# Flamingo block on one Trainium2 core: exponentials and moments reordered in the first stage, second products of the experts one unit later, bias product and gate rewritten in the second attention

## The chip, the cores and the metric

The kernel runs on one core of a Trainium2 chip. Its five engines run side by side and meet only at semaphores: TensorE (PE, with its weight loads, PEld, as a row of their own), VectorE (DVE), ScalarE (ACT), GpSimd (POOL), and SyncE (SP), whose queue starts most of the DMAs. The metric is the device time of one execution in microseconds.

## The reference, cut to what matters

Two layers, each an attention and a feed-forward part, over x of 32 sequences x 112 tokens x 256 and a context of 32 x 375 x 256. The kernel has one stage for each of the four lines.

```python
x = x + tanh(g_xattn[0]) * L0_xattn(layernorm(x), ctx)   # 16 heads of 16, softmax over 375, projection
x = x + tanh(g_ffn[0])   * L0_ffn(layernorm(x))          # top 2 of 8 experts, capacity 1120, gelu(a) * b
x = x + tanh(g_xattn[1]) * L1_xattn(layernorm(x), ctx)   # two directions and a gate, below
x = x + tanh(g_ffn[1])   * L1_ffn(layernorm(x))          # 8 of 4096 experts by product keys

# L1_xattn
c2s = softmax((q_c @ k_s.T) / 16) @ v_s                  # tokens look at the context
s2c = interp(softmax((q_s @ k_c.T) / 16) @ v_c)          # context looks at tokens, resampled 375 -> 112
gate = sigmoid(concat(c2s, s2c) @ Wg.T + bg)
return gate * c2s + (1 - gate) * s2c

# layernorm
(x - mean) / sqrt(var + 1e-5)
```

All products are in fp32.

## The kernel before

The stages are four functions that run one after the other with a barrier between them: `attend` (32 tiles, one sequence each), `experts` (40 units of 224 rows, five for each expert), `cross` (32 tiles) and `retrieve` (14 pairs of 128 rows, untouched by the change). Nothing schedules the work: each engine has a hand-written `step`, and `pipeline` calls it once for each step n with the tiles n - lag. Each piece stands behind an `if` of its own, and the order of these blocks is the order in which the engine executes them. An engine that waits for a semaphore holds back everything written behind that wait.

**attend.** In step n, PE projects tile n-1, computes row scores of tile n-2 (`rows_scores`, four parts) and column scores of tile n-3 (`column_scores`, three parts), weights the values of tile n-4 and routes tile n-5 to the experts. Row and column scores share four PSUM banks, `pSE`. So they alternate: DVE takes the maxima of a part of row scores (L391), ACT takes the exponentials of a part of column scores (L319), and each must be done before PE may write the other kind. The order on PE is row part 0, column part 0 (L512, L516), the last weighted values (L531), the query projection (L590), row part 1 (L501), key projection (L544), transposes of the routed tile (L603, which wait for DVE L452), column part 1. On ACT a step opens with `inverse_root` (L311, L312: Ln, then Exp) for the tile that is normalised (`norm`), the same for the routed tile (`route`), and then `exponent(score, 0)`. On DVE a step holds the routed tile's moments (L386, L387), then the block `late` (L427 to L442: 13 small instructions on slots and gates of the tile before), and behind it the moments of the tile that is normalised.

**experts.** For each unit PE transposes the rows (L773), computes the first products (L794, 16 matmuls into four banks), ACT applies Gelu (L736), DVE multiplies (L758) into `hT`, and PE computes the second products (L781). A step is: transposes of unit n, second products of unit n-2, first products of unit n-1. DVE has the copy of the second products (L752) ahead of the multiplications.

**cross.** PE computes the scores of the token direction (L1102, 375 columns) and of the context direction in three parts of 125 rows x 112 columns (L1109), each followed by a product of a row of ones with the row `dr` (L1110), which adds a bias. The normalisation's inverse root is on ACT (L977, L978). The gate is ACT's exp(-z) (L981), and on DVE 1 + e (L1023), a reciprocal (L1024), a product (L1025) and a sum (L1026) before the last multiply-add (L1029). GpSimd gathers the experts' rows (L936).

Of the kernel before, what the change touches and what calls it, by code (L numbers as in the profile page):

```python
# [17 lines left out]
ACT = mybir.ActivationFunctionType  # L18
# [4 lines left out]
KT = 3  # L23
# [93 lines left out]
def attend(nc, x, ctxT, wq, wk, wv, wp, bp, wg, gates, consts, x1_d, disp_d, slot_d, gate_d):  # L117
# [4 lines left out]
    with ctx:  # L122
# [178 lines left out]
        def _(act):  # L301
# [75 lines left out]
        def _(v):  # L377
# [23 lines left out]
            def step(norm, proj, top, score, out, route, late):  # L401
# [41 lines left out]
                if norm:  # L443
                    b, s, r = norm.b, norm.slot(2), norm.round(2)
                    moments(x_in[s], 16 * (r + 1), xt[:, s, :], stats[:, :], mv[:, s], stat_a)
# [211 lines left out]
def experts(nc, w1, w2, consts, disp_d, eout_d):  # L657
# [3 lines left out]
    with ctx:  # L661
# [79 lines left out]
        def _(v):  # L741
            def step(turn, up, down):
# [5 lines left out]
                if down:  # L748
                    s = down.slot(2)
                    v.wait_ge(y_ps, down.b + 1)  # L750
                    free(v, y_out[s], 16 * down.round(2))
                    v.tensor_copy(y[:, s].rearrange("p t d -> p (t d)"), pY[s][0:T, :]).then_inc(y_done, 1)  # L752
                if up:
                    s = up.slot(2)
                    for j in range(FT):
                        v.wait_ge(g_done, up.b * FT + j + 1)
                        free(v, y_ps, up.b - 1)
                        v.tensor_tensor(hT[:, s, j, :], act_g[:, j % 2, :], pH[j][:, CH:2 * CH], ALU.mult).then_inc(h_done, 1)  # L758

# [3 lines left out]
        def _(pe):  # L763
            pe.wait_ge(id_in, 16)

            def step(turn, up, down):
# [8 lines left out]
                if down:  # L775
                    s, ws = down.slot(2), down.place // PER
                    pe.wait_ge(h_done, (down.b + 1) * FT)
                    free(pe, y_done, down.b - 1)
                    for t in range(RT):
                        for j in range(FT):  # L780
                            mm = pe.matmul(pY[s][0:T, t * D:(t + 1) * D], hT[:, s, j, t * T:(t + 1) * T], w2_s[:, ws, j, :],  # L781
                                           start=j == 0, stop=j == FT - 1)
                    mm.then_inc(y_ps, 1)
                if up:
# [4 lines left out]
                    for j in range(FT):  # L789
# [6 lines left out]
                        mm.then_inc(h_ps, 1)  # L796

# [855 lines left out]
```

## Time and profile before

| | us |
|---|---|
| median of three runs | 2974.81 (2969.07 to 2974.97) |
| the profiled execution | 2975.55 |
| its span, first to last instruction | 2973.5 |
| `attend` | 0 to 887 |
| `experts` | 887 to 1333 |
| `cross` | 1333 to 1812 |
| `retrieve` | 1812 to 2973.5 |

Over the span PE is busy for 2651.3 us (89%), its weight loads for 2085.4 (70%), DVE 1770.3 (60%), ACT 805.5 (27%), POOL 185.5 (6%). A matmul's end is modelled, and an fp32 matmul of the program is two records or more in the trace. The shares are averages over four stages that have different limits. So each stage is read by one of its steady steps: what each engine does in it, in order of time, and where PE, which has most to do in all of them, waits.

### The profile page before, as it was taken

How to read it: one execution, taken by the hardware profiler on the slowest of the kernel's cores; microseconds unless marked ns; L12 is line 12 of the kernel's file. 1: busy time of each engine (PE TensorE's matmuls, PEld its weight loads, DVE VectorE, ACT ScalarE, POOL GpSimd, SP SyncE). 2: the span in 40 equal slices, each digit the busy share in tenths (PEclk: the TensorE clock that was granted, in tenths of full speed). 3: DMA queues.
4: the chain of work that ended last, by engine and by line, in shares of the span. 5: the costliest groups of instructions: out<-in, count | busy, mean ns of one | idle time of the engine just before them, and what ended most of it. 6: DMA issues, size and time to landing. Idle time of an engine off the chain costs nothing. (4 is left out here: it accounts for less than half of the span.)

```text
span 2973.5 us, 69207 instructions
## 1 busy us (share of the span) xinstructions
PE 2651.3 (89%) x27334; PEld 2085.4 (70%) x27334; DVE 1770.3 (60%) x5391; ACT 805.5 (27%) x1844; POOL 185.5 (6%) x224
## 2 busy tenths in 40 slices
PE   7888887788849999977999995889999999999999
PEld 4555555555538888866888884668888787878887
DVE  3555555555532222223888883697777777777783
ACT  3333333333321111112333331422222222222210
POOL 1011011110110000001111100000000000000000
PEclk9999999998969999998999996999999999999999
DMA  5122112221113222214333324000000000000000
GB/s 182 36 41 39 37 32 40 40 40 36 28 38 98 65 65 85 64 41 115 90 93 89 96 68 167 12 2 12 13 12 13 13 13 13 13 13 6 5 16 12
DMA packets 112563, 140.68 MB, mean 47 GB/s; under 512 B 25957, under 2 KB 101810, under 8 KB 111010
## 3 DMA queue, kind: packets, MB, share of 16 engines
q1 hardware_dynamic: 101922, 103.65, 12.8%
q0 software_dynamic: 10368, 33.04, 3.7%
q8 instruction: 214, 3.51, 0.5%
q14 instruction: 59, 0.48, 0.1%
HBM read 99.89 MB, written 36.76 MB: 46 GB/s over the span
## 5 line engine op out<-in xcount | busy, mean ns | idle before, releaser
L1515 PE MATMUL dbank<-g,u_s 128*128 128x256 f32 x1792 | 418.4, 388 | 22.6 <-DVE g L1480 11.4
L391 DVE TENSOR_REDUCE mx<-bankse 112x4 f32<-112x1500 f32 x128 | 220.2, 1721 | 326.5 <-PE bankse L501 326.5
L1531 PE MATMUL dbank<-xnT_d,dT 128*128 128x256 f32 x1792 | 408.5, 381 | 4.5 <-ACT g L1328 4.5
L1515 PEld LDWEIGHTS dbank<-g,u_s 128*128 128x128 f32 x1792 | 341.8, 194 | 91.9 <-issue 34.6
L1531 PEld LDWEIGHTS dbank<-xnT_d,dT 128*128 128x128 f32 x1792 | 342.2, 191 | 56.8 <-ACT g L1328 6.5
L1328 ACT ACTIVATE g<-dbank 128x512 f32<-128x512 f32 x224 | 133.4, 596 | 525.4 <-PE dbank L1531 525.3
L794 PE MATMUL ebank<-rowsT,w_s 128*128 128x224 f32 x1280 | 251.0, 355 | 0.1
L794 PEld LDWEIGHTS ebank<-rowsT,w_s 128*128 128x128 f32 x1280 | 244.0, 191 | 3.3 <-issue 0.4
L501 PE MATMUL bankse<-kT,qm 32*112 32x375 f32 x1024 | 132.2, 589 | 101.6 <-ACT probs L319 97.6
L1480 DVE TENSOR_TENSOR g<-wbank,g 128x512 f32<-128x512 f32 x224 | 144.2, 686 | 98.9 <-PE wbank L1551 93.1
L319 ACT ACTIVATE probs<-bankse 125x1792 f32<-125x1792 f32 x96 | 159.7, 1663 | 154.7 <-PE bankse L516 154.7
L758 DVE TENSOR_TENSOR hT<-act_g,ebank 128x224 f32<-128x224 f32 x160 | 62.0, 388 | 184.6 <-ACT act_g L736 184.6
L1551 PEld LDWEIGHTS wbank<-hotw,hotp 64*128 64x128 bf16 x10752 | 141.9, 92 | 41.5 <-issue 33.3
L781 PE MATMUL ebank<-w_s,hT 128*112 128x256 f32 x640 | 148.3, 385 | 20.3 <-DVE hT L758 20.3
L736 ACT ACTIVATE act_g<-ebank 128x224 f32<-128x224 f32 x160 | 57.2, 358 | 374.9 <-PE ebank L794 374.9
L1551 PE MATMUL wbank<-hotw,hotp 64*128 64x32 bf16 x10752 | 152.9, 173 | 6.2 <-DVE hotp L1395 3.0
L781 PEld LDWEIGHTS ebank<-w_s,hT 128*112 128x112 f32 x640 | 110.0, 177 | 50.8 <-DVE hT L758 26.7
L1395 DVE TENSOR_TENSOR hotp<-iotab,pc 128x2048 bf16<-128x2048 bf16 x112 | 136.5, 1219 | 0.0
L501 PEld LDWEIGHTS bankse<-kT,qm 32*112 32x112 f32 x1024 | 41.6, 189 | 131.2 <-ACT probs L319 93.0
L544 PE MATMUL bank<-ct,wk_s 128*128 128x375 f32 x256 | 126.0, 626 | 0.0
L1569 PE MATMUL dbank<-cw,xnT_d 128*128 128x512 f32 x224 | 117.8, 650 | 3.0 <-ACT sim L1364 2.0
L752 DVE COPY y<-ebank 112x512 f32<-112x512 f32 x40 | 27.7, 692 | 132.8 <-PE ebank L781 132.8
(242 smaller groups left out, 4022.1 us busy)
## 6 DMA issues: line engine op xcount, KB each, us to landing
ct<-in_ctxT SPq DMA_DIRECT2D x32, 375.0 KB, 3.3
ct_c<-in_ctxT SPq DMA_DIRECT2D x32, 375.0 KB, 3.2
cn<-in_ctx SPq DMA_DIRECT2D x32, 375.0 KB
disp_d<-zeros POOLq DMA_DIRECT2D x8, 1120.0 KB, 16.6
rows<-disp_d SPq DMA_DIRECT2D x40, 224.0 KB, 2.6
eout_d<-y POOLq DMA_DIRECT2D x40, 224.0 KB, 2.7
w_s<-in_w SPq DMA_DIRECT2D x8, 1024.0 KB, 5.7
x_d<-x SPq DMA_DIRECT2D x64, 112.0 KB, 6.3
```

Source lines behind the costliest of these rows:

```text
L319: act.activation(probs[:, s, t, :, :], pSE[0:KP, :, 0:4 * T], ACT.Exp, scale=SCALE0).then_inc(e_done, 1)
L391: v.reduce_max(mx[:, :, k], pSE[0:T, :, 0:M], axis=X_AXIS).then_inc(s_max, 1)
L501: mm = pe.matmul(pSE[0:T, r, 0:M], qm[g, s, m, e, :], kT[g, s, m, :], start=True, stop=True)
L544: mm = pe.matmul(pKV[m][:, 0:M], wk_s[:, h, m * 128:(m + 1) * 128], ct[:, s, h, :], start=h == 0, stop=h == DH - 1)
L781: mm = pe.matmul(pY[s][0:T, t * D:(t + 1) * D], hT[:, s, j, t * T:(t + 1) * T], w2_s[:, ws, j, :], start=j == 0, stop=j == FT - 1)
L794: mm = pe.matmul(pH[j][:, g * CH:(g + 1) * CH], w1_s[:, ws, h, col:col + 128], rowsT[:, s, h, :], start=h == 0, stop=h == DH - 1)
L1328: act.activation(g[:, d.slot(2), c:c + 2, :].rearrange("p c t -> p (c t)"), bD[u][:, 0:4 * P], ACT.Gelu).then_inc(g_done, 1)
L1395: v.tensor_tensor(hotp[:, n % 2].rearrange("p t (c d) -> p t c d", d=2), iotab[:, :].rearrange("p (c d) -> p c d", d=2).unsqueeze(1).broad ...
L1480: ins = v.tensor_tensor(here, wbank[n % 2][:, t, :].rearrange("p (n c) -> p c n", c=NC), here, ALU.mult)
L1515: mm = pe.matmul(bU[:, h * 2 * P:(h + 1) * 2 * P], u_s[:, c, h * 128:(h + 1) * 128], g[:, s, c, :], start=c == 0 and h == 0, stop=c == NC ...
L1531: mm = pe.matmul(bD[u][:, cc * 2 * P:(cc + 1) * 2 * P], dT[:, h, c, :], xnT[:, s, h, :], start=h == 0, stop=h == DH - 1)
L1551: mm = pe.matmul(wbank[n % 2][:, t, tok * NC:(tok + 1) * NC], hotp[picks, n % 2, tok, :], hotw[picks, n % 2, tok, part, :], start=part == ...
```

## The change

In `attend`, ACT's step takes `exponent(score, 0)` first, then the routed tile's inverse root, then the normalised tile's. DVE takes the moments of the normalised tile ahead of the block `late`. In `experts`, PE and DVE take the second products and their copy behind the first products and the multiplications of the same step. In `cross`, the three bias products become one of 336 columns that opens the accumulation; the inverse root is an add and a power of -0.5 on GpSimd; the gate is tanh(z/2) on ACT and two multiply-adds on DVE, with the table set that ACT loads chosen for exp and tanh.

```diff
 # attend, ScalarE
             def step(norm, proj, score, out, route):
+                if score:
+                    exponent(score, 0)
+                if route:
+                    inverse_root(stat_d, route.b + 1, mv2[:, 1:2], lnv2[:, :], rstd2[:, :], rstd_d)
                 if norm:
                     s = norm.slot(2)
                     inverse_root(stat_a, norm.b + 1, mv[:, s, 1:2], lnv[:, s:s + 1], rstd[:, s:s + 1], rstd_a)
-                if route:
-                    inverse_root(stat_d, route.b + 1, mv2[:, 1:2], lnv2[:, :], rstd2[:, :], rstd_d)
-                if score:
-                    exponent(score, 0)
 # attend, VectorE: ahead of "if late:" instead of behind it
+                if norm:
+                    b, s, r = norm.b, norm.slot(2), norm.round(2)
+                    moments(x_in[s], 16 * (r + 1), xt[:, s, :], stats[:, :], mv[:, s], stat_a)
                 if late:
...
 # experts, TensorE (and VectorE alike): "if down:" behind "if up:"
-                if down:
-                    s, ws = down.slot(2), down.place // PER
-                    pe.wait_ge(h_done, (down.b + 1) * FT)
...
                 if up:
...
+                if down:
+                    s, ws = down.slot(2), down.place // PER
+                    pe.wait_ge(h_done, (down.b + 1) * FT)
...
 # cross, GpSimd, behind the gathers of the step
+                if x:
+                    hold(pool, stat_done, x.b + 1, gpass)
+                    pool.tensor_tensor(vare[:, :], mv[:, 1:2], eps[:, :], ALU.add).then_inc(vare_done, 1)
+                    pool.wait_ge(vare_done, x.b + 1)
+                    pool.tensor_tensor(rstd[:, :], vare[:, :], root[:, :], ALU.pow).then_inc(rstd_done, 1)
+
+            pipeline(pool, B, (0, 1), PEEL, step, PERIOD)
 # cross, ScalarE
-            act.preload_act_table_set("natural_log_exp_and_others")
+            act.preload_act_table_set("exp_and_others")
...
-                    chain.done(act.activation(lnv[:, :], mv[:, 1:2], ACT.Ln, bias=eps[:, 0:1]))
-                    act.activation(rstd[:, :], lnv[:, :], ACT.Exp, scale=-0.5).then_inc(rstd_done, 1)
...
-                    act.activation(ge[:, :], gl[:, :], ACT.Exp, scale=-1.0).then_inc(ge_done, 1)
+                    act.activation(ge[:, :], gl[:, :], ACT.Tanh, scale=0.5).then_inc(ge_done, 1)
 # cross, VectorE
-                    chain.done(v.tensor_scalar(gr[:, :], ge[:, :], 1.0, None, ALU.add))
-                    chain.done(v.reciprocal(gr[:, :], gr[:, :]))
-                    chain.done(v.tensor_tensor(df[:, :], df[:, :], gr[:, :], ALU.mult))
-                    chain.done(v.tensor_tensor(df[:, :], df[:, :], s2c, ALU.add))
+                    chain.done(v.scalar_tensor_tensor(df[:, :], ge[:, :], 1.0, df[:, :], ALU.add, ALU.mult))
+                    chain.done(v.scalar_tensor_tensor(df[:, :], df[:, :], 0.5, s2c, ALU.mult, ALU.add))
 # cross, TensorE
+                    pe.matmul(bS2[0:KP, 0:KT * T].rearrange("p (t q) -> p t q", t=KT), onerow[0:1, 0:KP],
+                              dr[:, s, :].unsqueeze(1).broadcast_to((1, KT, T)), start=True, stop=False)
                     for t in range(KT):
-                        out = bS2[0:KP, t * T:(t + 1) * T]
                         for h in range(DH):
-                            pe.matmul(out, ct[:, s, h, t * KP:(t + 1) * KP], aT[:, s, 1, h, :], start=h == 0, stop=False)
-                        mm = pe.matmul(out, onerow[0:1, 0:KP], dr[:, s, :], start=False, stop=True)
+                            mm = pe.matmul(bS2[0:KP, t * T:(t + 1) * T], ct[:, s, h, t * KP:(t + 1) * KP], aT[:, s, 1, h, :],
+                                           start=False, stop=t == KT - 1 and h == DH - 1)
```

On ScalarE in `attend`, the change of one step to the next stood like this (`lnv` and `mv` are the normalised tile's, `lnv2` and `mv2` the routed tile's, L45 clears a semaphore):

```order
L332 COPY vt<-bank2 125x16x16
L45 ISA
L311 ACTIVATE lnv<-mv,eps 112x1
L312 ACTIVATE rstd<-lnv 112x1
L45 ISA
L311 ACTIVATE lnv2<-mv2,eps 112x1
L312 ACTIVATE rstd2<-lnv2 112x1
L319 ACTIVATE probs<-bankse 125x1792
L345 COPY oraw<-bank3 128x448
```

and stands now like this:

```order
L332 COPY vt<-bank2 125x16x16
L319 ACTIVATE probs<-bankse 125x1792
L45 ISA
L311 ACTIVATE lnv2<-mv2,eps 112x1
L312 ACTIVATE rstd2<-lnv2 112x1
L45 ISA
L311 ACTIVATE lnv<-mv,eps 112x1
L312 ACTIVATE rstd<-lnv 112x1
L345 COPY oraw<-bank3 128x448
```

The first exponentials of a step have moved ahead of both inverse roots, and the two roots have changed places.

On TensorE in `experts`, steady steps read like this before (`ident_b` is the transposes' identity, `w_s` the weights of either product):

```order
L794 MATMUL ebank<-rowsT,w_s 128x224 x16
L773 MATMUL ebank<-ident_b,rows 128x112 x4
L781 MATMUL ebank<-w_s,hT 112x256 x8
L794 MATMUL ebank<-rowsT,w_s 128x224 x16
L773 MATMUL ebank<-ident_b,rows 128x112 x4
```

and now, with the first products at L785 and the second at L794:

```order
L785 MATMUL ebank<-rowsT,w_s 128x224 x16
L794 MATMUL ebank<-w_s,hT 112x256 x8
L773 MATMUL ebank<-ident_b,rows 128x112 x4
L785 MATMUL ebank<-rowsT,w_s 128x224 x16
L794 MATMUL ebank<-w_s,hT 112x256 x8
```

The second products have moved behind the first products of the next unit.

On GpSimd in `cross`, the queue held nothing but gathers behind its two fills:

```order
L926 MEMSET eps_c 112x1
L928 MEMSET onerow 1x128
L936 DMA er<-eout_d,slots 112x256 x16
```

and holds the inverse roots between them now:

```order
L929 MEMSET onerow 1x128
L931 MEMSET root 112x1
L941 DMA er<-eout_d,slots 112x256 x4
L945 TENSOR_TENSOR vare<-mv_c,eps_c 112x1
L947 TENSOR_TENSOR rstd_c<-vare,root 112x1
L941 DMA er<-eout_d,slots 112x256 x2
L945 TENSOR_TENSOR vare<-mv_c,eps_c 112x1
L947 TENSOR_TENSOR rstd_c<-vare,root 112x1
L941 DMA er<-eout_d,slots 112x256 x2
```

The add and the power of tile n stand behind the two gathers of tile n+1 and ahead of those of tile n+2.

## Rows read from the trace of the kernel before

**Rows 1.** Windows: stretch, its us, busy us (instructions) by engine, PEclk, DMA share, GB/s.

```profile
0.00:887.00 887.00, 703.43 (x7648) 450.99 (x7648) 471.97 (x1345) 300.86 (x547) 94.85 (x115) 0.90 0.21 48
45.00:105.00 60.00, 51.57 (x635) 32.71 (x637) 31.24 (x57) 22.68 (x36) 1.94 (x3) 1.00 0.12 34
887.00:1333.00 446.00, 409.28 (x2080) 373.33 (x2080) 111.46 (x240) 58.48 (x161) 26.63 (x40) 0.98 0.22 70
1333.00:1812.00 479.00, 445.08 (x2828) 364.00 (x2828) 352.54 (x904) 150.40 (x546) 63.55 (x66) 0.96 0.32 88
```

**Rows 2.** Waits of PE, whole span: us in total, times, longest.

```profile
PE bankse L501 <- ACT probs L319: 97.6, 61, 3.6
```

**Rows 3.** Timeline of a step of attend: start, us, instruction, idle before and releaser.

```profile
424.40 0.95 PE L516 MATMUL bankse<-qm,kT 32*125 32x224 f32 x16
...
426.00 1.15 PE L590 MATMUL bank<-xnT,wq_s 128*128 128x112 f32 x8
...
427.17 0.43 DVE L386 BATCH_NORM_STATS2 stats<-xt 112x6 f32<-112x256 f32 x1
...
428.74 1.66 ACT L319 ACTIVATE probs<-bankse 125x1792 f32<-125x1792 f32 x1
...
430.46 1.61 PE L501 MATMUL bankse<-kT,qm 32*112 32x375 f32 x8 [3.32 <-ACT probs L319]
...
433.77 0.40 DVE L452 TENSOR_SCALAR xn<-x,mv,rstd 112x256 f32<-112x256 f32 x1
```

**Rows 4.** Timeline of ACT in attend: a step's first two exponentials, three steps.

```profile
109.34 1.65 ACT L319 ACTIVATE probs<-bankse 125x1792 f32<-125x1792 f32 x1
...
117.35 1.66 ACT L319 ACTIVATE probs<-bankse 125x1792 f32<-125x1792 f32 x1 [1.06 <-PE bankse L516]
...
454.38 1.66 ACT L319 ACTIVATE probs<-bankse 125x1792 f32<-125x1792 f32 x1
...
460.90 1.67 ACT L319 ACTIVATE probs<-bankse 125x1792 f32<-125x1792 f32 x1 [0.79 <-PE bankse L516]
...
773.46 1.66 ACT L319 ACTIVATE probs<-bankse 125x1792 f32<-125x1792 f32 x1
...
780.69 1.66 ACT L319 ACTIVATE probs<-bankse 125x1792 f32<-125x1792 f32 x1 [0.77 <-PE bankse L516]
```

**Rows 5.** Timeline of PE in the step of 454.38: row part 1.

```profile
456.10 0.90 PE L501 MATMUL bankse<-kT,qm 32*112 32x375 f32 x8 [3.25 <-ACT probs L319]
```

**Rows 6.** Timeline of the weight loads in a steady step of experts.

```profile
1012.68 3.29 PEld L781 LDWEIGHTS ebank<-w_s,hT 128*112 128x112 f32 x16 [0.69 <-DVE hT L758]
...
1016.01 6.08 PEld L794 LDWEIGHTS ebank<-rowsT,w_s 128*128 128x128 f32 x32
```

**Rows 7.** Timeline of a steady step of cross: weight loads and DVE.

```profile
1552.31 1.02 PEld L1102 LDWEIGHTS cbank<-ct_c,aT 128*112 128x112 f32 x4
...
1553.48 0.72 PEld L1109 LDWEIGHTS cbank<-aT,ct_c 128*125 128x125 f32 x4
...
1554.30 0.29 PEld L1110 LDWEIGHTS cbank<-dr,onerow 1*125 1x125 f32 x2
...
1554.70 0.51 PEld L1109 LDWEIGHTS cbank<-aT,ct_c 128*125 128x125 f32 x4
...
1554.81 0.18 DVE L1066 BATCH_NORM_AGGREGATE mv_c<-st_c 112x2 f32<-112x6 f32 x1
...
1556.72 0.20 PEld L1116 LDWEIGHTS cbank<-cst_c,xn_c 112*128 112x128 f32 x2
...
1560.62 1.75 DVE L1024 RECIPROCAL gr<-gr 112x256 f32<-112x256 f32 x1
...
1563.51 0.48 DVE L1029 SCALAR_TENSOR_TENSOR x<-df,tg_c,res 112x256 f32<-112x256 f32 x1 [0.21 <-DVE df L1026]
```

**Rows 8.** Timeline, POOL in attend: a gather behind DVE's word, an add.

```profile
426.99 0.95 POOL L292 DMA_INDIRECT disp_d<-xn,sent  x1 [23.71 <-DVE sent L435]
...
429.19 0.74 POOL L285 TENSOR_TENSOR xr<-xr,bias 112x256 f32<-112x256 f32 x1
```

More of the change, by code:

```diff
@@ L747, in step @@
                     v.tensor_copy(rowsT[:, s].rearrange("p h c -> p (h c)"), pT[s][:, 0:DH * CH]).then_inc(t_done, 1)
-                if down:
[L749 to L752, printed above, removed]
                 if up:
@@ L758, in step @@
                         v.tensor_tensor(hT[:, s, j, :], act_g[:, j % 2, :], pH[j][:, CH:2 * CH], ALU.mult).then_inc(h_done, 1)
+                if down:
+                    s = down.slot(2)
+                    v.wait_ge(y_ps, down.b + 1)
+                    free(v, y_out[s], 16 * down.round(2))
+                    v.tensor_copy(y[:, s].rearrange("p t d -> p (t d)"), pY[s][0:T, :]).then_inc(y_done, 1)
             pipeline(v, UNITS, (0, 1, 2), 2 * PER, step, 2 * PER)
@@ L774, in step @@
                     mm.then_inc(t_ps, 1)
-                if down:
-                    s, ws = down.slot(2), down.place // PER
-                    pe.wait_ge(h_done, (down.b + 1) * FT)
[L778 to L783, printed above, removed]
                 if up:
@@ L796, in step @@
                         mm.then_inc(h_ps, 1)
+                if down:
+                    s, ws = down.slot(2), down.place // PER
+                    pe.wait_ge(h_done, (down.b + 1) * FT)
+                    free(pe, y_done, down.b - 1)
+                    for t in range(RT):
+                        for j in range(FT):
+                            mm = pe.matmul(pY[s][0:T, t * D:(t + 1) * D], hT[:, s, j, t * T:(t + 1) * T], w2_s[:, ws, j, :],
+                                           start=j == 0, stop=j == FT - 1)
+                    mm.then_inc(y_ps, 1)
             pipeline(pe, UNITS, (0, 1, 2), 2 * PER, step, 2 * PER)
@@ L844, in cross @@
         x2, res = sb("x2", [T, 4, D]), sb("res", [T, D])
-        st, mv, lnv, rstd = sb("st_c", [T, 6]), sb("mv_c", [T, 2]), sb("lnv_c", [T, 1]), sb("rstd_c", [T, 1])
+        st, mv, rstd = sb("st_c", [T, 6]), sb("mv_c", [T, 2]), sb("rstd_c", [T, 1])
+        vare, root = sb("vare", [T, 1]), sb("root", [T, 1])
         xn, xnT = sb("xn_c", [T, D]), sb("xnT_c", [128, DH, T])
@@ L875, in cross @@
         x3_out = [sem(f"x3_out{s}") for s in range(2)]
-        (x2_done, stat_done, rstd_done, xn_done, xt_ps, xnT_done, a_ps, a_done, v_ps, v_done,
+        (x2_done, stat_done, vare_done, rstd_done, xn_done, xt_ps, xnT_done, a_ps, a_done, v_ps, v_done,
          s1_ps, s2_ps, n1_done, n2_done, e1_done, e2_done, t1_ps, t1_done, p2_done,
          c_ps, c_done, y_ps, y_done, gt_ps, gt_done, g_ps, gl_done, ge_done, x3_done, kept) = (sem(n + "_c") for n in (
-             "x2_done stat_done rstd_done xn_done xt_ps xnT_done a_ps a_done v_ps v_done "
+             "x2_done stat_done vare_done rstd_done xn_done xt_ps xnT_done a_ps a_done v_ps v_done "
              "s1_ps s2_ps n1_done n2_done e1_done e2_done t1_ps t1_done p2_done "
@@ L928, in _, with step @@
             pool.memset(onerow[:, :], 1.0).then_inc(setup, 1)
-            def step(load):
-                b, s = load.b, load.slot(2)
-                hold(pool, meta_in[s], 32 * (load.round(2) + 1), gpass)
-                if not (isinstance(b, int) and b < 2):
-                    hold(pool, x2_done, b - 1, gpass)
-                for k in range(2):
-                    pool.indirect_dma_start(er[:, s, k, :], None, eout_d, bass.IndirectOffsetOnAxis(ap=slots[:, s, k:k + 1], axis=0),
-                                            bounds_check=E * CAP - 1, oob_is_err=False).then_inc(er_in[s], 16)
-            pipeline(pool, B, (0,), PEEL, step, PERIOD)
+            pool.wait_ge(setup, 2)
+            pool.memset(root[:, :], -0.5).then_inc(setup, 1)
+            pool.wait_ge(setup, 3)
+            def step(load, x):
+                if load:
+                    b, s = load.b, load.slot(2)
+                    hold(pool, meta_in[s], 32 * (load.round(2) + 1), gpass)
+                    if not (isinstance(b, int) and b < 2):
+                        hold(pool, x2_done, b - 1, gpass)
+                    for k in range(2):
+                        pool.indirect_dma_start(er[:, s, k, :], None, eout_d, bass.IndirectOffsetOnAxis(ap=slots[:, s, k:k + 1], axis=0),
+                                                bounds_check=E * CAP - 1, oob_is_err=False).then_inc(er_in[s], 16)
+                if x:
[4 more added lines that the diff above has]
+            pipeline(pool, B, (0, 1), PEEL, step, PERIOD)
         @block.scalar
```

8 lines of the change are left out of this document (1 added, 7 removed).

## The prediction, as it was made before the changed kernel ran

> **What bounds the kernel now.** I began with the windows by stage [rows 1], since a kernel of four stages has four bounds. PE is busy for 703 of 887 us in `attend`, 409 of 446 in `experts` and 445 of 479 in `cross`, so what a stage can lose is what PE waits for, and what it can lose beyond that is PE's own work. `attend` alone shows a granted clock clearly under full, 0.90. The table of PE's waits [rows 2] names one large wait, 97.6 us of row scores waiting for exponentials. I then read the timeline of one steady step in each stage, because a wait table tells who was late, not what made it late.
>
> In `attend` [rows 3] the column scores of part 0 end at 424.40 + 0.95 = 425.35. Their exponential starts at 428.74, 3.4 us later, and ACT had nothing large to do in between: it stood at `inverse_root(norm)`, whose moments DVE computes only after the block `late`, from 427.17 on. PE, which goes on with weighting and projection until 426.00 + 1.15 = 427.15, waits until 430.46. That is the stall of 3.31 us. Behind it the row scores take 1.61 us, in another step 0.90 [rows 5]: the lower and the upper of TensorE's two levels (1.2 and 2.4 GHz). In `experts` [rows 6] the weight loads of the second products wait 0.69 us for the multiplication of the unit just finished. In `cross` [rows 7] PE has no wait in a steady step; the stage is PE's own work there, and DVE's slow gate (1.75 us of reciprocal) lies beside it.
>
> **The change, `attend`.** With the exponential first on ACT, it can start when the column scores are there, at about 425.42, and ends 1.66 us later, at 427.08. PE reaches the row scores at 427.15. So the wait of 3.31 us goes in full, and what comes last is PE's own queue, by less than 0.1 us. Nothing is lost on ACT: the two roots (four instructions, about 1 us together) run from 427.1 to 428.1, while PE computes row part 1 and DVE takes its maximum. The routed root is wanted by DVE L452, which stands behind that maximum and starts 1.7 us after the row scores end (432.07 to 433.77), so at 427.15 + 0.90 + 1.7 = 429.75 now. DVE takes the moments 0.66 us earlier and ends `late` that much later, at 427.17 + 0.66 = 427.8, and the row scores come at 428.05: the cover is 0.2 us. If it were gone, each 0.1 us would cost 0.1 us a step. The moved moments wait for x, which was there in the row without any idle time [rows 3]; behind them only `late` is queued, which feeds the routing gathers and two small DMAs. No DMA is issued by a moved piece itself, and SP's queue is passed by none.
>
> How many steps: from the exponential at 109.34 to that at 773.46 there are 26 steps with both inverse roots, 26.56 us each on average. The stall makes 26 x 3.31 = 86 us. The rest of the 97.6 us is short waits at the two ends of the stage and about 0.2 us a step at row part 2, which stays. I take 90 us for what goes.
>
> Then the clock. The distance between a step's first and second exponential holds the stretch behind the stall. It is 8.01 us in the first of these steps, 7.23 in the last, 6.52 where the clock did not fall [rows 4]; the mean of the 26 is 7.61. What the clock costs is therefore 26 x 1.09 = 28 us. I expect all of it back, since in the stretch from 45 to 105 us, before `late` enters, PE's waits are about 1 us and the granted clock is 1.00 [rows 1]. Bounds: 0 (the remaining short waits keep it down) to 28. I take 28, as the nearest stretch of the same stage shows. `attend` gains 90 + 28 = 118 us.
>
> The Trainium skill, page "TensorE: Matmul & The Clock Gate", section "A second HAM failure mode: psum-queue depth-cycling", speaks against this: short idle times between groups of matmuls can be enough to let the clock swing. By it the gain of this stage would be 90 us and not 118. The trace of 45 to 105 us does not bear that out; what a step of 22 us does, no row shows.
>
> **The change, `experts`.** Forty times the order becomes first products, second products, transposes. What `hT` waits for is then covered by the second products' predecessor, six microseconds of first products. The weight loads are the tighter row: 3.33 us from the start of L781's to L794's, with 0.69 us idle ahead of them [rows 6]. The idle time goes, 40 x 0.69 = 28 us. The bounds are 20 us (if PE's modelled 0.5 us of idle time was the true one) and 28. The copy of the second products to SBUF comes some 6 us later in the step, and the DMA to `eout_d` on POOL's queue with it; nobody waits for either within the stage, except the very last, whose order has not changed. Weights for the next expert are asked for when second products are done, now a few us later; they are needed more than a unit later. I cost both at nothing.
>
> **The change, `cross`.** One group of four records on a 128 x 112 operand and one bias product take turns. A bias product occupies the weight-load row for 0.40 us (1554.30 to 1554.70), three of them 1.20 us. The new one has 336 columns in two passes. Token scores have 375 columns and take 1.17 us in four passes (1552.31 to 1553.48), 0.29 each, so two passes of 336 cost 2 x 0.29 x 336/375 = 0.53 us [rows 7]. Saved: 0.67 us a tile, with bounds 0.6 (two full passes of 375) and 0.8 (one old bias product), and 32 x 0.67 = 21 us, since PE is the bound of this stage. The waits ahead of it (`v_done`, `e2_done`) are those of before, at the same place.
>
> DVE loses an add, the reciprocal and one net multiply: from the reciprocal to L1029 it takes 1563.51 - 1560.62 = 2.89 us, and two multiply-adds at the 0.48 us of L1029 replace it, so at least 1.9 us a tile. In a steady step that is worth nothing, as PE is the bound. In the last two tiles nothing on PE covers the gate, and I take 2 x 1.9 = 4 us. Tanh costs what exp costs on ACT.
>
> The inverse root goes from ACT to POOL, and there the trace has no such operation. How much may it take? Variance is ready at 1554.99 and PE takes the transposes at 1556.72; L1072 between them needs 0.5. DVE will stand 1.9 us earlier, PE's place in the step 0.7 earlier. The room is 1.73 - 0.5 + 1.9 - 0.7 = 2.4 us. Against that: POOL's gather in `attend` starts at 426.99, six instructions of about 0.2 us after the one that releases it and just before `late` ends, so it answered DVE in about 1 us, and an add of 256 elements in each row took 0.74 [rows 8]. For one element in each row the add is between 0.1 and 0.74, the power likewise or more. With 1 us for the answer that makes 1.2 to 2.5 us, at the upper end all of the room; I take 1.5, nearer the lower end as the tile has a 256th of the elements, so it stays covered. The wait on POOL holds the gathers of tile n+2 behind it. DVE takes that tile's rows a whole step after the root, so a delay of 1 to 2 us costs nothing.
>
> The Trainium skill, "GPSIMD Engine Reference", section "Engine selection", says to leave elementwise arithmetic to VectorE, as GpSimd is about twice as slow for two inputs. The rows agree: 0.74 us against DVE's 0.40 for 256 elements. By that rule the move costs time on POOL, and by the room above none in the sum.
>
> **The sum.** 90 + 28 + 28 + 21 + 4 = 171 us. The profiled execution took 2975.55 us (span 2973.5), within 1 us of the median of 2974.81, so I forecast 2975.55 - 171 = 2804.5, say 2804 us. `retrieve` only starts earlier.
>
> **The rivals.** *Clock:* the stall goes but short waits keep the clock down in parts. Then 28 us stay, 2832. For it: the step keeps several waits of 0.4 to 0.9 us. Against: rows 1.
>
> *A new stall in `attend`:* DVE becomes late for row part 1, since its cover is 0.2 us. `late` is 13 dependent instructions; if they and the moments ended 1.5 us later than the row scores, 26 x 1.5 = 39 us would stay, 2843. Against it: DVE is busy 472 of 887 us.
>
> *No gain in `experts`:* the change does not do what it says there, because another wait of PE (for banks or for the rows) stands right behind the one removed: 2832. Nothing in rows 6 points to one.
>
> *Slow power on POOL.* If variance to inverse root takes more than 2.4 us, each us beyond it is 32 us, since DVE stands still in front of xn and PE behind it. At 4 us the time is 2804 + 32 x 1.6 = 2855. It ends slower than before from 2.4 + 171/32 = 7.7 us on; at 8.5 us the time is 2804 + 32 x 6.1 = 2999. A power computed in software could be that slow; 0.74 us for 256 elements speaks against it.
>
> **How the numbers follow.** Forecast case 0.66, with a range of its own of 2786 to 2822 (the bounds of the bias product, 20 to 28 us in `experts`, the ends of `attend`). Clock 0.11. New stall in `attend` 0.07. No gain in `experts` 0.04. POOL between 2.4 and 7.7 us 0.09, beyond that 0.03. The range of 2784 to 2838 holds the forecast case, the clock, `experts` and the mild half of POOL's. Of the chances, a measurement can tell 0.2% (6 us) from no change: faster 0.96, same 0.01, slower 0.03.
>
> **What would show it.** In `attend`: no wait of more than 0.3 us at row part 1, a step of 26.56 - 3.31 - 1.09 = 22.2 us, first to second exponential 6.5 us apart in every step, granted clock 0.98 or more, the stage 118 us shorter. In `experts`: no wait at the second products, a step shorter by 0.7 us. In `cross`: a step shorter by 0.67 us, the one bias product at 0.53 us of the weight-load row, the power ready within 2.4 us of the variance, no table load within the loop. The prediction is wrong if the granted clock of `attend` stays near 0.90, or if PE waits at the transposes of `cross`.

## The result

The changed kernel takes 2811.53 us (median of four runs, 2809.03 to 2813.39) against 2973.01 (2969.07 to 2974.97): a ratio of 0.9454, 95% interval 0.9439 to 0.9469, or 161.5 us less. Measured again on another chip it is 0.9451 (0.9437 to 0.9465). The forecast of 2804 is 7.5 us too low, the range of 2784 to 2838 holds the time, and "faster" came true.

The span is 2808.9 us, against 2973.5. By windows of the kernel after (columns as in [rows 1]; `attend`, `experts`, `cross`, and 98 to 680 us, the steady part of `attend`):

```profile
0.00:781.00 781.00, 655.75 (x7648) 428.28 (x7648) 483.69 (x1345) 301.66 (x547) 95.66 (x115) 0.96 0.24 55
781.00:1196.50 415.50, 398.68 (x2080) 371.13 (x2080) 111.14 (x240) 58.49 (x161) 26.71 (x41) 0.98 0.24 75
1196.50:1648.00 451.50, 422.20 (x2700) 338.03 (x2700) 290.57 (x840) 137.75 (x482) 89.85 (x131) 0.96 0.33 94
98.00:680.00 582.00, 518.18 (x6212) 338.64 (x6213) 393.54 (x1091) 241.79 (x442) 69.60 (x78) 0.99 0.23 45
```

`attend` ends 106 us earlier (781.21 against 887.20), `experts` is 30.7 us shorter (from there to the first weights that `cross` asks for, 415.2 against 446.0), and `cross` 26.7 us (from those weights to the first load of `retrieve`, 453.7 against 480.4). `retrieve` itself is 1.2 us shorter. The granted clock of `attend` is 0.96, up from 0.90 [rows 1]. POOL, which now has the inverse roots of `cross`, is busy for 212.7 us instead of 185.5.

PE's waits in the kernel after (us in total, times, longest): the 97.6 us of [rows 2] are 10.3, and the routed tile's transposes (L603), which waited 10.9 us in the kernel before, are now at the top of the table.

```profile
PE bank L603 <- DVE xn L452: 39.7, 31, 4.1
...
PE bankse L501 <- ACT probs L319: 10.3, 34, 1.2
...
PE cbank L1120 <- DVE xn_c L1075: 7.1, 3, 6.4
```

A steady step of `attend` after, to be laid beside [rows 3]:

```profile
436.73 0.95 PE L516 MATMUL bankse<-qm,kT 32*125 32x224 f32 x16
...
437.05 0.43 DVE L386 BATCH_NORM_STATS2 stats<-xt 112x6 f32<-112x256 f32 x1
...
437.74 1.67 ACT L319 ACTIVATE probs<-bankse 125x1792 f32<-125x1792 f32 x1 [5.29 <-PE bankse L516]
...
438.32 1.15 PE L590 MATMUL bank<-xnT,wq_s 128*128 128x112 f32 x8
...
439.46 0.90 PE L501 MATMUL bankse<-kT,qm 32*112 32x375 f32 x8
...
442.06 0.92 DVE L452 TENSOR_SCALAR xn<-x,mv,rstd 112x256 f32<-112x256 f32 x1
442.08 0.74 POOL L285 TENSOR_TENSOR xr<-xr,bias 112x256 f32<-112x256 f32 x1
...
443.22 0.38 PE L603 MATMUL bank<-cst,xn 112*128 112x112 f32 x2 [1.40 <-DVE xn L452]
```

The exponential starts 0.06 us after the column scores have ended, where it took 3.4 us before. PE reaches the row scores with no idle time of its own, and they run at the 2.4 GHz level, 0.90 us as in [rows 5]. But DVE L452 takes 0.92 us in place of 0.40 [rows 3], beside an add on POOL that starts at the same moment, and PE waits 1.40 us for it. The row of before shows no such length. Over the 26 steady steps L452 takes 0.83 us or more in 14 of them, 0.48 to 0.58 in five and its old 0.40 in seven. A collision between these two was nowhere in the forecast.

A steady unit of `experts` (weight loads, beside [rows 6]) has lost its wait:

```profile
1002.86 3.39 PEld L794 LDWEIGHTS ebank<-w_s,hT 128*112 128x112 f32 x16
...
1006.29 0.55 PEld L773 LDWEIGHTS ebank<-ident_b,rows 112*128 112x128 f32 x4
...
1006.80 5.98 PEld L785 LDWEIGHTS ebank<-rowsT,w_s 128*128 128x128 f32 x32
```

A steady tile of `cross`, beside [rows 7]:

```profile
1422.28 1.03 PEld L1105 LDWEIGHTS cbank<-ct_c,aT 128*112 128x112 f32 x4
...
1423.57 0.18 DVE L1069 BATCH_NORM_AGGREGATE mv_c<-st_c 112x2 f32<-112x6 f32 x1
...
1423.85 0.29 PEld L1109 LDWEIGHTS cbank<-dr,onerow 1*125 1x125 f32 x2 [0.54 <-issue]
...
1423.94 0.19 POOL L945 TENSOR_TENSOR vare<-mv_c,eps_c 112x1 f32<-112x1 f32 x1 [8.09 <-DVE mv_c L1069]
...
1424.20 0.57 POOL L947 TENSOR_TENSOR rstd_c<-vare,root 112x1 f32<-112x1 f32 x1
...
1424.61 1.38 PEld L1113 LDWEIGHTS cbank<-aT,ct_c 128*125 128x125 f32 x12 [0.47 <-issue]
...
1424.81 0.41 DVE L1075 TENSOR_SCALAR xn_c<-x,mv_c,rstd_c 112x256 f32<-112x256 f32 x1 [0.72 <-POOL rstd_c L947]
...
1425.90 0.25 PEld L1120 LDWEIGHTS cbank<-cst_c,xn_c 112*128 112x128 f32 x2
```

Token scores to transposes of x take 3.62 us there, 4.41 before. POOL answers DVE 0.19 us after the variance (1423.75 to 1423.94), and the root is ready 1.02 us after it. DVE then has the normalised tile done 0.68 us before PE takes it. The step is 12.67 us on average, against 13.42.

### The profile page after: what moved, and what is told of

It reads as the page before. It is cut to its first block and busy times, and to the rows that moved or that the text cites. A ratio compares the mean times of both kernels' runs of the same rounds, so it can differ in the third digit from the quotient of the medians.

```text
span 2808.9 us, 68884 instructions
## 1 busy us (share of the span) xinstructions
PE 2566.5 (91%) x27206; PEld 2034.1 (72%) x27206; DVE 1719.4 (61%) x5327; ACT 792.3 (28%) x1779; POOL 212.7 (8%) x289
## 5 line engine op out<-in xcount | busy, mean ns | idle before, releaser
L785 PE MATMUL ebank<-rowsT,w_s 128*128 128x224 f32 x1280 | 250.6, 354 | 0.1
L785 PEld LDWEIGHTS ebank<-rowsT,w_s 128*128 128x128 f32 x1280 | 240.1, 191 | 0.7 <-issue 0.4
L794 PE MATMUL ebank<-w_s,hT 128*112 128x256 f32 x640 | 144.5, 379 | 0.0
L501 PE MATMUL bankse<-kT,qm 32*112 32x375 f32 x1024 | 118.5, 532 | 15.0 <-ACT probs L319 10.3
L794 PEld LDWEIGHTS ebank<-w_s,hT 128*112 128x112 f32 x640 | 113.3, 177 | 22.3
L1403 DVE TENSOR_TENSOR hotw<-hotc,rp 128x1536 bf16<-128x1536 bf16 x112 | 106.4, 950 | 0.0
L292 POOL DMA_INDIRECT disp_d<-xn,sent x64 | 60.3, 942 | 605.1 <-DVE sent L438 572.1
L552 PE MATMUL bank<-wv_s,ct 128*125 128x256 f32 x384 | 104.5, 396 | 0.0
```

The source lines that it names most:

```text
L501: mm = pe.matmul(pSE[0:T, r, 0:M], qm[g, s, m, e, :], kT[g, s, m, :], start=True, stop=True)
L785: mm = pe.matmul(pH[j][:, g * CH:(g + 1) * CH], w1_s[:, ws, h, col:col + 128], rowsT[:, s, h, :], start=h == 0, stop=h == DH - 1)
```

## The experiments

The theory going in was that each part earns what its stage lost: ACT's order the stall of `attend` and its clock, the new order in `experts` its wait, the bias product `cross`. The rivals were that the moments carry a part of `attend`, that short waits hold the clock down, and that the root on POOL is close to its limit. After the result two questions were added: where the 12 us went that `attend` gained less than forecast, and whether they can be had back.

Two differences between single traces are not read as effects below. The first of the 25 steady steps of `attend` begins at 102.1 to 102.9 us in some of the kernels with ACT's new order and at 105.7 to 106.3 in others with the same code of that stage, and the last stretch of `attend` differs by as much. So a stage's end is uncertain by some 4 us in one trace, and the length of its steps says more.

### Both edits of attend alone

The kernel before with the changed `attend` (both of its hunks in the change above).

> The kernel before with both edits of attend and nothing else. By the two traces attend ended 106 us earlier with the whole change, so 2973 - 106 = 2867 us if the stages' gains are independent. The rival, that part of this gain belongs to a shared cause (the clock, the DMA queues), would show as less than 95 us here. Row part 1 waits for no exponential longer than 0.3 us in a steady step; DVE L452 lasts 0.9 us where POOL's L285 started with it.

Measured: 2868.94 us, ratio 0.9662 (0.9635 to 0.9689); the profiled execution is the fastest of the four, span 2860.0. The stage ends at 777.52, with the 39.7 us of waits at L603. So two thirds of the gain are this stage's, and L452's collision comes with it.

### ScalarE's order alone

```diff
 # attend, VectorE, against the changed attend: the moments behind "late" again
-                if norm:
-                    b, s, r = norm.b, norm.slot(2), norm.round(2)
-                    moments(x_in[s], 16 * (r + 1), xt[:, s, :], stats[:, :], mv[:, s], stat_a)
                 if late:
...
+                if norm:
+                    b, s, r = norm.b, norm.slot(2), norm.round(2)
+                    moments(x_in[s], 16 * (r + 1), xt[:, s, :], stats[:, :], mv[:, s], stat_a)
                 if top:
                     maxima(top, 1)
```

> Attend with the exponential first on ACT, but DVE's moments of the normalised tile still behind the routing block. My theory: the stall came from what ACT had in front of the exponential, so this edit alone gives all of it, 2866 to 2870 us. Rival: the moments' place is what matters, since the inverse root of the normalised tile is late; then at least 30 us of the 106 us are missing, 2900 us or more.

Measured: 2863.16 us, 0.9636 (0.9614 to 0.9659), span 2858.9. ACT's order alone is worth the whole gain of the two edits; the intervals overlap. The clock of the steady part is 1.00, L452 has a median of 0.405 us, and PE's waits at L603 are 33.1 us instead of 39.7. What the early moments do is to move `late`, with it POOL's gathers, and with these POOL's add onto L452: here the add mostly starts 0.5 to 0.7 us ahead of L452, in the kernel after within 0.06 us of it where the two collide. In the order of before the moments do cut the stall (next experiment), since the exponential stands behind their root there. Once it doesn't, they cost a little: the 25 steady steps are 22.17 us each here, and 22.42 with both edits. (That `attend` ends at 777.34 here and no earlier is its start, 3.6 us later in this trace.)

### Moments ahead alone

```diff
 # attend, ScalarE, against the changed attend: the order of before
-                if score:
-                    exponent(score, 0)
-                if route:
...
                 if norm:
...
+                if score:
+                    exponent(score, 0)
```

> Attend with DVE's moments ahead of the routing block and ACT's order of before. Moments are then ready at about 425.45 in the step of the trace, both roots done at 426.4, so the exponential starts 1.0 us late and not 3.4: a wait of about 0.9 us at row part 1 is left of 3.3. With it the clock no longer falls. 26 x 2.4 + 28 = 90 us, 2883 us. If the clock's part needs the whole stall gone, it is 26 x 2.4 = 62 us, 2911 us.

Measured: 2883.13 us, 0.9697 (0.9668 to 0.9727), span 2882.0, the expected time. The stage ends at 799.20. Timeline and PE's wait in this kernel:

```profile
398.64 1.72 DVE L391 TENSOR_REDUCE mx<-bankse 112x4 f32<-112x1500 f32 x1 [1.18 <-PE bankse L501]
...
406.22 1.67 ACT L319 ACTIVATE probs<-bankse 125x1792 f32<-125x1792 f32 x1
...
407.94 0.90 PE L501 MATMUL bankse<-kT,qm 32*112 32x375 f32 x8 [0.88 <-ACT probs L319]
```

```profile
PE bankse L501 <- ACT probs L319: 34.8, 61, 1.2
```

Without a change to ACT's order the stall falls from 3.3 us to 0.9, and the clock of 98 to 680 us is 0.99 all the same. That is the strongest evidence on the rival "clock": waits of 0.9 us at L501 and as much at L603 in a step leave it up, where the 3.3 us of [rows 3] did not.

### experts alone

The kernel before with the changed `experts`.

> Only the experts' order. The two traces give 30.8 us between the start of experts and that of cross, the weight loads' idle time of 40 x 0.69 gives 28: 2942 to 2945 us. Rival: PE's modelled 0.5 us of idle time is the true one, 20 us, 2953 us.

Measured: 2942.58 us, 0.9904 (0.9881 to 0.9927), 30 us. The part stands by itself and adds up.

### The bias product alone

The kernel before with only the bias block of `cross` changed.

> The kernel before with only the one bias product of 336 columns. The step of cross is 12.67 us in the changed kernel and 13.42 before; PE is the bound in both, so the whole 0.75 us x 32 = 24 us should be the bias product's: 2949 us. The forecast's price of it was 21 us. Rival: DVE's shorter gate has a part in the shorter step; then less than 15 us here, and the step stays above 12.9 us.

Measured: 2959.84 us, 0.9953 (0.9936 to 0.9969). That is 14 us less than the kernel before measured beside it (2973.94), with an interval of 9 to 19, where the theory said 21 and more: a miss, and the rival named above is what came. The step is 13.00 us (22 steps from 1402.91 to 1688.96), not 12.7. Its timeline shows what holds it:

```profile
1557.40 0.18 DVE L1066 BATCH_NORM_AGGREGATE mv_c<-st_c 112x2 f32<-112x6 f32 x1
...
1558.18 0.41 DVE L1072 TENSOR_SCALAR xn_c<-x,mv_c,rstd_c 112x256 f32<-112x256 f32 x1 [0.26 <-ACT rstd_c L978]
...
1558.65 0.41 PE L1117 MATMUL cbank<-cst_c,xn_c 112*128 112x112 f32 x2 [0.28 <-DVE xn_c L1072]
...
1562.68 1.75 DVE L1024 RECIPROCAL gr<-gr 112x256 f32<-112x256 f32 x1
```

PE takes the transposes 1.07 us after the variance in every steady step now, which is ACT's root and DVE's normalisation and nothing else, and in nine of them it shows a wait for DVE; in the kernel before they came 1.33 to 1.74 us after it and PE waited in no steady step. With 0.75 us less of work on PE, DVE's chain with its slow gate is what bounds the stage. The first four of these steps, which still live on DVE's lead, are 12.67 to 12.74 us long.

### Root and gate alone

The kernel before with the changed `cross`, but its three old bias products.

> The kernel before with only cross's other two edits: the inverse root on POOL and the tanh gate. The step stays at 13.42 us, since PE is the bound; what is gained is the last tiles' gate, 4 us: 2969 us. Rival: the root on POOL makes PE wait at the transposes, and the time is 2973 us or more.

Measured: 2967.43 us, 0.9979 (0.9968 to 0.9989), 6.5 us less than the kernel before measured beside it. The step stays at 13.42 us to the hundredth; by the trace `cross` is 5.8 us shorter, all of it at its two ends. With the bias product alone it is 15.6 us shorter, with both 26.7, so 5.3 us come only from the two together. In the steady steps alone the part is larger: over the last 28 of them the bias product gains 12.0 us, root and gate nothing, both together 20.9. That is the 13.00 less 12.67 us of a step; at the ends, on the other hand, the two do not add up in full. The root and the gate were not tried apart, so which of them lets DVE come ahead is argued from their lengths (from L1023 to the end of the gate DVE takes 2.1 us less, and nothing of either root), not shown.

### A slower root: two and five powers more

```diff
 # cross, GpSimd, ahead of the power (two times here, five times in the other kernel)
+                    pool.tensor_tensor(spare[:, :], vare[:, :], root[:, :], ALU.pow).then_inc(spared, 1)
+                    pool.wait_ge(spared, x.b * 2 + 1)
+                    pool.tensor_tensor(spare[:, :], vare[:, :], root[:, :], ALU.pow).then_inc(spared, 1)
+                    pool.wait_ge(spared, x.b * 2 + 2)
```

> The changed kernel with two more powers of the same size between the add and the power on POOL (their result is not used), to measure how much time the root has. By the trace a power and its semaphore take 0.64 us, so variance to root goes from 1.0 to 2.3 us. The forecast gave it a room of 2.4 us: then 2812 us as without them. The trace of the changed kernel shows the transposes 2.15 us behind the variance, less 0.5 us for the normalisation, a room of 1.65 us: then 0.65 us x 32 = 21 us more, 2832 us.

> The same with five more powers: variance to root 4.2 us. With a room of 1.65 us and 32 us for each us beyond it: 2.55 x 32 = 82 us more, 2893 us. With the forecast's room of 2.4 us: 58 us more, 2870 us. If DVE or POOL can run ahead and hide the chain, both this and the run with two stay within 10 us of 2812 us.

Measured: 2833.27 us (0.9523, 0.9506 to 0.954) with two more, 2932.64 (0.9854, 0.9832 to 0.9876) with five. Each power takes 0.55 us, one every 0.63. Two of them bring the root to 2.3 us after the variance, within the 2.4 us that the prediction gave it, and the time goes up by 22 us. So that room was wrong. That 2832 us were expected and 2833 came is in part luck. The 2.15 us from variance to transposes, less 0.5 for L1075, belong to the tightest of four kinds of tile: they are 2.15, 2.33, 2.16 and 2.42 us in turn, which makes a mean room of 1.76. By it a steady step should grow by 0.5 us, and it grows by 0.51 (28 steps), 14 us in all; another 6 come from the stage's first three steps, which nobody had priced. The wait rows, of the kernel with two more and of that with five:

```profile
PE cbank L1124 <- DVE xn_c L1079: 17.2, 22, 7.7
```

```profile
PE cbank L1130 <- DVE xn_c L1085: 78.2, 32, 9.6
```

With five, the time is 40 us above the 2893 that were expected, and the 121 us of loss are more than the waits of PE. The window of its `cross` shows a granted clock of 0.91, where with two more it is 1.00 from 1400 to 1600 us. Its steady steps are of two lengths. Six of 28 take 14.9 to 15.3 us, about what the longer chain makes of them (12.67 + 4.2 - 1.76 = 15.1); the others take 16.5 to 17.3, some 1.7 more, 37 us in all. The window, and two neighbouring steps from transposes to transposes:

```profile
1400.00:1700.00 300.00, 261.80 (x1517) 212.30 (x1516) 163.80 (x479) 77.68 (x275) 99.54 (x162) 0.91 0.26 74
...
1460.45:1475.42 14.97, 13.00 (x83) 10.28 (x84) 8.81 (x26) 4.26 (x15) 5.66 (x10) 1.00 0.28 80
1475.42:1492.30 16.88, 14.64 (x83) 11.90 (x83) 9.10 (x27) 4.26 (x15) 5.45 (x10) 0.90 0.26 74
```

In each step PE waits for the normalised tile:

```profile
1442.60 0.55 POOL L957 TENSOR_TENSOR rstd_c<-vare,root 112x1 f32<-112x1 f32 x1
1443.18 0.41 DVE L1085 TENSOR_SCALAR xn_c<-x,mv_c,rstd_c 112x256 f32<-112x256 f32 x1 [3.88 <-POOL rstd_c L957]
...
1443.65 0.41 PE L1130 MATMUL cbank<-cst_c,xn_c 112*128 112x112 f32 x2 [2.06 <-DVE xn_c L1085]
```

So the rival "slow power" has the mechanism right, and the slope as long as the clock stays up; beyond that it is too cheap. In the steady steps of these runs the lower clock came with waits of 2 us and more and not with shorter ones, but a wait of 2 us alone does not say which level a step gets: the short steps hold it too.

### The add away from L452

```diff
 # attend, GpSimd, ahead of the add of the bias to xr
                     hold(pool, xr_in[s], 16 * (r + 1), gpass)
+                    hold(pool, xn_a, upto(b + 5, B), gpass)
```

POOL's add waits until DVE has normalised the tiles of the step (L457, which follows L453), so the two can't overlap. Lines of this kernel are one higher.

> The changed kernel, in which POOL's add of the bias to xr waits until DVE has written xn of the same step, so that the two no longer start together. Theory: L452 lasts 0.40 us alone and 0.84 to 0.92 when POOL's L285 has started up to 0.05 us before it, as the two hold each other off at SBUF; the median of the steady steps is 0.84. Then every L452 is 0.41 us here, the step of attend falls from 22.4 to 22.1 us, and the time by 26 x 0.35 = 9 us, to 2802 us. Rival: L452 is long because of something else in that place (the gathers of POOL, the clock, its semaphore); then it stays at 0.84 and the time at 2811 us, or above it since the gathers come 3 us later.

Measured: 2802.46 us, 0.9429 (0.9415 to 0.9443). Measured beside it the changed kernel took 2809.83 (2807.88 to 2811.2), so the one line is worth 7.4 us, and no execution of the one reached the other's range. The tile views, of the kernel after and of this one (durations of one in ns: least, median, most):

```profile
L452 DVE TENSOR_SCALAR xn<-x,mv,rstd x26: 403/838/918, 106.9 to 667.6; 112x256 f32<-112x256 f32 x26
```

```profile
L453 DVE TENSOR_SCALAR xn<-x,mv,rstd x26: 403/404/406, 107.1 to 659.6; 112x256 f32<-112x256 f32 x26
```

The waits at the routed transposes fall from 39.7 to 32.5 us, and `attend` ends at 773.01 instead of 781.21. This is the fastest version found, 0.26% below the changed kernel. Even here PE waits 0.9 us for DVE at the routed tile's transposes in a steady step, 21.9 us over the 25, where it waited 2.7 us over the same steps before the change: with the stall gone PE comes to these transposes ahead of DVE.

### The add cut to one column

```diff
-                    pool.tensor_tensor(xr[:, s, :], xr[:, s, :], bias[:, :], ALU.add).then_inc(xr_done, 1)
+                    pool.tensor_tensor(xr[:, s, 0:1], xr[:, s, 0:1], bias[:, 0:1], ALU.add).then_inc(xr_done, 1)
```

This kernel leaves the projection's bias out of 255 of the 256 columns. Its order and its waits are those of the changed kernel.

> The changed kernel with POOL's add cut to one column of 256 (the projection's bias is left out of the other columns), at its old place. By the theory L452 falls to between 0.40 and 0.55 us, as the add itself is about 0.2 us long, and the time to about 2803 us; where the add stands does not matter then.

Measured: 2803.35 us (2799.02 to 2807.34), 0.9424 (0.9407 to 0.9441). The add takes 0.2 us (up to 0.35 where DVE is just ahead), L452 0.404. Where the kernel with the later add might have owed its gain to any shift of POOL's queue, this one moves nothing and takes only the size away: it is POOL's add that costs DVE its time. The 6.5 us of gain rest on the medians. The profiled execution is the slowest of the four; its 25 steady steps are 22.29 us each, between the 22.43 of the kernel after and the 22.11 with the later add, and its `attend` ends at 781.09, no earlier than in the kernel after.

### The bias product last

```diff
 # cross, TensorE, on top of the kernel with the later add
-                    pe.matmul(bS2[0:KP, 0:KT * T]..., onerow[0:1, 0:KP], dr[:, s, :]..., start=True, stop=False)
                     for t in range(KT):
                         for h in range(DH):
...
+                    mm = pe.matmul(bS2[0:KP, 0:KT * T]..., onerow[0:1, 0:KP], dr[:, s, :]..., start=False, stop=True)
```

> As the kernel whose add waits for xn, and in cross the bias product of 336 columns closes the accumulation instead of opening it. In the changed kernel the loads ahead of it and behind it stand still for 0.54 and 0.47 us, because it streams 336 columns over a single row while the next load waits. Theory: the cost is the product's own streaming, so its place does not matter: within 3 us of the run with the add alone. Rival: its place between two groups of other shape costs 0.3 us or more a tile, and the time differs by 10 us or more.

Measured: 2803.97 us, 0.9436 (0.9422 to 0.945), 1.5 us from the kernel with the later add and within its interval. Whether the row of ones opens or closes the accumulation doesn't matter for the time. From token scores to transposes it is 3.62 us in both; the idle 0.54 us ahead of the row's load is gone, and from the first of the twelve loads of the scores to what follows them it is 1.70 us instead of 1.29.

## Why the prediction was right, and where it was off

**attend, 118 us forecast, 106 measured.** The mechanism is right: the wait at L501 went (97.6 to 10.3 us), the clock of the steady part went from 0.91 to 0.99, and "moments alone" and "ACT's order alone" show that the stall was ACT's order. The step was forecast at 22.2 us. It is 22.43 (25 steps from 102.50 to 663.32), and 22.11 without the collision (25 steps from 102.65 to 655.29). The term that was mis-sized is the step itself: it took L452 at its 0.40 us of [rows 3], and the two rows that collide, L452 and L285 at 0.74 us, both stood in [rows 3, 8], 4.6 us apart. What the change does to their distance was not asked. Against 26.56 us (the mean of the 25 distances between the 26 exponentials that the prediction counts), the 25 steps gained 103.3 us where 4.4 each would be 110. The other 5 us are at the ends, where the prediction took 90 for the sum of waits, four more than 26 steps of 3.31. The head up to the first of these steps gained 6.8 us, but the drain, from the last one to the end of the stage, became 4.1 us longer (117.9 against 113.7), at a granted clock of 0.76 against 0.78. In the kernel with the later add it is as long (117.7), so it isn't the collision. With the same code of `attend` and nothing else changed it is 114.9, so part of it is what traces differ by anyway; the kernels with the old order have 113.4 to 115.1. Why the drain runs longer stays open.

**The clock.** The 28 us were priced by the distance from a step's first exponential to its second, 7.61 us on average, to become 6.5 in every step. It is 6.80 on average in the kernel after, 6.44 to 6.68 in 12 of the 26 steps and 6.95 to 7.05 in the others, and 6.52 on average with the later add. So the clock's 28 us all came back, and the collision took 7 of them away again in the same row. The rival of 2832 fell, and the Trainium skill's "TensorE: Matmul & The Clock Gate", section "A second HAM failure mode: psum-queue depth-cycling", which spoke for it, is not borne out by waits of this size: 0.99 to 1.00 in every kernel whose waits in a step of `attend` are 0.9 to 1.4 us. In the kernel with five more powers the granted clock did swing, with waits of 2 us a step.

**The cover of 0.2 us on DVE** held in the form that mattered: L501 came no later for it, and the maximum started at 440.43, 0.07 us after the row scores ended. The cost of that edit at nothing is right for its own path and wrong for what hangs behind `late`: the prediction named the gathers and the two small DMAs that would come later, and not that POOL's add stands behind the gathers.

**experts, 28 us forecast, 30.7 measured.** No step of it failed, and 30 us come with this part alone; the weight loads were the right row to read.

**cross, 21 + 4 us forecast, 26.7 measured.** The step was to be 0.67 us shorter and is 0.75, but from other parts. The bias product occupies the load row for 0.76 us (1423.85 to 1424.61), not 0.53, and has 0.54 us of idle ahead of it. Against that the twelve loads of the scores run as one group, 1.29 us to the transposes. In all, the token scores, the bias and the context scores take 1.57 + 0.76 + 1.29 = 3.62 us, where token scores and the six alternating groups took 1.17 + 3.24 = 4.41 [rows 7]. A price by columns alone left out what the change from one group to the next costs, for the new product and for the groups that are gone; how much of it belongs to which is argued, since with the row of ones at the end the parts are other ones and their sum is the same. "In a steady step that is worth nothing", said of the gate, is the sentence that was wrong: alone it is worth nothing there, but without it and the root's move the bias product earns 0.42 of its 0.75 us. PE was the bound of the stage by less than the amount taken from it.

**The root on POOL, forecast ready 1.5 us after the variance, room 2.4.** It is 1.02 and 1.65. The answer of POOL is 0.2 us, not 1; the 1 us was read off a gather with six instructions between, an upper bound taken as a value. The room has two errors. It began with 1.73 us from variance to transposes, the longest of the four kinds of tile in the kernel before, where the mean is 1.59. And it assumed that DVE would stand 1.9 us earlier by its whole saving; in the kernel with root and gate alone that stretch has a mean of 3.06, so it was 1.47. With the 0.7 that PE comes earlier this makes 1.59 - 0.5 + 1.47 - 0.7 = 1.86 us, and the kernel after shows 1.65 in the tightest tile and 1.76 on average. The root stays covered, by 0.6 us instead of 0.9. The threshold from which the rival loses was too high by 0.6 to 0.75 us, so that its chance was put too low for the reason given. The Trainium skill's rule on elementwise work ("GPSIMD Engine Reference", section "Engine selection"), about twice as slow as VectorE for two inputs, agrees with the like rows, 0.74 us against the 0.42 of DVE's two-input L1026. The prediction compared with L452, which has one input. No run has the root on DVE. Against ACT's two instructions (L977, L978, 0.49 us together) POOL's two take 0.76, and no time is lost.

**The sum.** 106.0 + 30.7 + 26.7 us, and 1.2 by which `retrieve` is shorter, are the 164.6 us of the span. The 171 of the forecast are too much by 12 in `attend`, and too little by 2.7 in `experts`, 1.7 in `cross` and that 1.2. So the total is nearer than its largest part: nearly half of the 12 us is covered by luck. Of the signs that were named, four did not come: steps of 22.2 us, exponentials 6.5 us apart in every step, a stage shorter by 118 us, and the bias product at 0.53 us.

## What to carry over

When two edits cut the same wait, the second has nothing left to earn, but it still moves what stands behind it: follow every queue that its semaphores feed, and ask what will then run at the same moment as what. When PE bounds a stage, find out by how much: a saving larger than the distance to the next engine is paid only if that engine is made faster too. A chain of small instructions has its own price for answer and start, which is read off neighbours of that kind, not off a gather.

## What the runs showed of the hardware

An add of two operands in SBUF on GpSimd and a one-input multiply-and-add on VectorE hold each other up. In the kernel after, three steps:

```profile
128.56 0.40 DVE L452 TENSOR_SCALAR xn<-x,mv,rstd 112x256 f32<-112x256 f32 x1
128.67 0.87 POOL L285 TENSOR_TENSOR xr<-xr,bias 112x256 f32<-112x256 f32 x1
```

```profile
172.14 0.92 DVE L452 TENSOR_SCALAR xn<-x,mv,rstd 112x256 f32<-112x256 f32 x1
172.15 0.74 POOL L285 TENSOR_TENSOR xr<-xr,bias 112x256 f32<-112x256 f32 x1
```

```profile
150.39 0.55 DVE L452 TENSOR_SCALAR xn<-x,mv,rstd 112x256 f32<-112x256 f32 x1
150.68 0.84 POOL L285 TENSOR_TENSOR xr<-xr,bias 112x256 f32<-112x256 f32 x1
```

Where DVE has a lead of 0.11 us it takes its 0.40 and POOL pays (0.87 for 0.74); where the two start together, DVE pays (0.92 for 0.40). In all 14 steps of the long kind DVE ends 0.15 to 0.17 us after the add does. An add that starts 0.5 us or more ahead costs DVE nothing ("ACT's order alone": L452 0.40). The Trainium skill says in "SBUF — State Buffer", section "SBUF: two separate sides", that the ports which the two engines share are an exclusive lock, held for a whole instruction by the one that starts first, where the VectorE instruction is in a mode that uses both ports or has two inputs in SBUF. The first two pairs agree, if L452 is in such a mode, which no run shows. The third doesn't quite: DVE is 0.29 us ahead and yet both are lengthened (four steps of 26 are of this kind), and no run here says why.

A power of one element in each of 112 rows takes 0.55 to 0.57 us on GpSimd, three times the add of the same size (0.19), and a semaphore from VectorE is answered within 0.2 us. In `cross`, the granted clock was 0.91 in the kernel whose steps hold a wait of 2 us, 1.00 in its short steps (14.97 us) and 0.90 in its long ones (16.88), and 1.00 (1400 to 1600 us) in the changed kernel and in that with two more powers, whose steps are 12.67 and 13.0 to 13.4 us.
